# Softmax probabilities in two attention stages: transpose first, Exp in the eviction

### What is the reference?

```python
# first graph layer: 128 frames of 64 nodes, 8 heads of 16
scores = jnp.einsum('fnhd,fmhd->fhnm', q, k) / jnp.sqrt(jnp.asarray(D, x.dtype))
mask = (adj > 0)[None, None, :, :]
scores = jnp.where(mask, scores, jnp.asarray(-1000000000.0, x.dtype))
attn = jax.nn.softmax(scores, axis=-1)
t = jnp.einsum('fhnm,fmhd->fnhd', attn, v).reshape(F, N, C)
...
# attention: 128 sequences of 64 tokens, 4 query heads, 2 key heads of 32
scores = jnp.einsum('bhtd,bhsd->bhts', q, k) / jnp.sqrt(jnp.float32(HD))
scores = jnp.where(causal[None, None], scores, jnp.float32(-1e+30))
att = jax.nn.softmax(scores, axis=-1)
y = jnp.einsum('bhts,bhsd->bhtd', att, v)
```

### What does the change do?

The Exp in place on `s` is taken out of both stages, with its semaphore. TensorE transposes the raw differences as soon as VectorE has written them, and ScalarE's eviction of the transposed bank applies Exp with the scale instead of Copy. The order of all other steps is as before.

```diff
--- before.py
+++ after.py
@@ -350,9 +350,9 @@
 
         xn_ready = sig("xn_ready", PG)
         xT_ready, q_ready, k_ready = sig("xT_ready"), sig("q_ready", 4), sig("k_ready", 4)
-        v_ready, e_ready, pt_ready = sig("v_ready", 2), sig("e_ready", PG), sig("pt_ready", PG)
+        v_ready, pt_ready = sig("v_ready", 2), sig("pt_ready", PG)
         y1T_ready, hT_ready = sig("y1T_ready"), sig("hT_ready")
-        act_signals = [xn_ready, xT_ready, q_ready, k_ready, v_ready, e_ready, pt_ready, y1T_ready, hT_ready]
+        act_signals = [xn_ready, xT_ready, q_ready, k_ready, v_ready, pt_ready, y1T_ready, hT_ready]
 
         rs0_ready, rs1_ready, rs2_ready = sig("rs0_ready"), sig("rs1_ready"), sig("rs2_ready")
         y1m, y1_ready, y1b_ready = sig("y1m"), sig("y1_ready"), sig("y1b_ready")
@@ -485,7 +485,7 @@
                 def probs_T(i, p):
                     if not runs(i):
                         return
-                    pe.wait_ge(*e_ready.now(i, p))
+                    pe.wait_ge(*s_ready.now(i, p))
                     pe.wait_ge(*pt_ready.now(i, p - 1))
                     for hp in range(4):
                         ins = pe.transpose(bPT[:, 128 * hp:128 * hp + 128],
@@ -628,18 +628,12 @@
                         r = slice(64 * h2, 64 * h2 + 64)
                         act.activation(vs[b][r, :, :, h2, 0:D0], bv[r, :, :, :], ACT.Copy).then_inc(v_ready.sem, 1)
 
-                def exp(i, p):
-                    if not runs(i):
-                        return
-                    act.wait_ge(*s_ready.now(i, p))
-                    act.activation(s[:, p % 2, :, :], s[:, p % 2, :, :], ACT.Exp, scale=0.25).then_inc(e_ready.sem, 1)
-
                 def probs_T(i, p):
                     if not runs(i):
                         return
                     act.wait_ge(*pe_pt.now(i, p))
                     act.wait_ge(*pe_o.now(i, p - 2))
-                    act.activation(pt[:, p % 2, :, :].rearrange("m h n -> m (h n)"), bPT[:, :], ACT.Copy)\
+                    act.activation(pt[:, p % 2, :, :].rearrange("m h n -> m (h n)"), bPT[:, :], ACT.Exp, scale=0.25)\
                        .then_inc(pt_ready.sem, 1)
 
                 def ffn_T(i):
@@ -659,18 +653,14 @@
                     act.activation(hT[:, :], bF[:, :], ACT.Relu, bias=b1[:, 0:1]).then_inc(hT_ready.sem, 1)
 
                 def step(g, b):
-                    exp(g, 0)
                     ffn_h(g - 2)
                     head_xT(g + 1)
                     probs_T(g, 0)
                     head_q(g + 1, 1 - b)
-                    exp(g, 1)
                     probs_T(g, 1)
                     head_k(g + 1, 1 - b)
-                    exp(g, 2)
                     probs_T(g, 2)
                     head_v(g + 1, 1 - b)
-                    exp(g, 3)
                     probs_T(g, 3)
                     ffn_T(g - 1)
                     head_xn(g + 2)
@@ -1561,11 +1551,11 @@
     x2_ready, ms_ready = sig("x2_ready"), sig("ms_ready")
     dve_signals = [bn, part, vs_ready, inv_ready, in_ready, vn_ready, turned, r_ready, mx_ready, s_ready,
                    rc_ready, y_ready, x2_ready, ms_ready] + R.dve_signals
-    hT_ready, v_ready, e_ready, pt_ready = sig("hT_ready"), sig("v_ready", 4), sig("e_ready", 2), sig("pt_ready", 2)
+    hT_ready, v_ready, pt_ready = sig("hT_ready"), sig("v_ready", 4), sig("pt_ready", 2)
     q_ready, k_ready = sig("q_ready", 2), sig("k_ready", 2)
     yT_ready, fT_ready = sig("yT_ready"), sig("fT_ready")
     h_ready, sq_ready, flat_ready = sig("h_ready", PG), sig("sq_ready", PG), sig("flat_ready", PG)
-    act_signals = [hT_ready, v_ready, e_ready, pt_ready, q_ready, k_ready, yT_ready, fT_ready,
+    act_signals = [hT_ready, v_ready, pt_ready, q_ready, k_ready, yT_ready, fT_ready,
                    h_ready, sq_ready, flat_ready] + R.act_signals
     root_ready = sig("root_ready")
     pool_signals = [root_ready]
@@ -1686,7 +1676,7 @@
         def probs_T(i, u):
             if not runs(i):
                 return
-            pe.wait_ge(*e_ready.now(i, u))
+            pe.wait_ge(*s_ready.now(i, u))
             for n in range(4):
                 ins = pe.transpose(S_BANKS[u][:, 128 * n:128 * n + 128],
                                    s[:, u, n, :, :].rearrange("n k m -> n (k m)"), ident[:, :])
@@ -1808,19 +1798,12 @@
                 act.activation(k[:, :, n, :], bP1.rearrange("c (f n) -> c f n", f=FR), ACT.Copy,
                                scale=kvsel[:, n:n + 1]).then_inc(k_ready.sem, 1)
 
-        def exp(i, u):
-            if not runs(i):
-                return
-            act.wait_ge(*s_ready.now(i, u))
-            su = s[:, u, :, :, :].rearrange("n f k m -> n (f k m)")
-            act.activation(su, su, ACT.Exp, scale=float(D1) ** -0.5).then_inc(e_ready.sem, 1)
-
         def probs_T(i, u):
             if not runs(i):
                 return
             act.wait_ge(*pe_pt.now(i, u))
             act.wait_ge(*pe_o.before(i))
-            act.activation(pt[:, 4 * u:4 * u + 4, :].rearrange("m f n -> m (f n)"), S_BANKS[u][:, :], ACT.Copy)\
+            act.activation(pt[:, 4 * u:4 * u + 4, :].rearrange("m f n -> m (f n)"), S_BANKS[u][:, :], ACT.Exp, scale=float(D1) ** -0.5)\
                .then_inc(pt_ready.sem, 1)
 
         def out_T(i):
```

### Where does the old version spend its time?

How to read it: one execution, slowest core, us unless ns; L and a number is a source line. 1 busy time by engine, 2 the same in 40 slices (tenths; PEclk the granted TensorE clock), 3 DMA queues, 4 the chain that set the end, 5 groups by cost and what they waited for, 6 DMA issues and landing times. The chain is left out here.

```text
span 1492.9 us, 32014 instructions
## 1 busy us (share of the span) xinstructions
PE 1180.9 (79%) x8595; PEld 1004.2 (67%) x8595; DVE 1029.2 (69%) x3960; ACT 742.6 (50%) x1864; POOL 869.1 (58%) x742
## 2 busy tenths in 40 slices
PE   5888888767888772599999994666775089999996
PEld 3666656557878772488888883545554079989995
DVE  3788888999888874367777765667775435565554
ACT  5777777546676772133333331434443035555553
POOL 3466666552556777344444442245776748887887
PEclk9999999979898995799999997879777579999999
DMA  7300000000000111466666664233421225545553
GB/s 188 54 2 2 2 1 2 2 1 1 30 30 32 39 41 57 141 196 196 196 196 196 196 209 138 84 93 92 122 94 60 78 50 72 71 63 71 71 69 45
DMA packets 126249, 122.53 MB, mean 82 GB/s; under 512 B 16576, under 2 KB 108096, under 8 KB 126128
## 3 DMA queue, kind: packets, MB, share of 16 engines
q1 hardware_dynamic: 92720, 85.65, 20.4%
q0 software_dynamic: 32960, 35.36, 12.0%
q10 hardware_dynamic: 448, 0.10, 0.0%
HBM read 76.71 MB, written 44.34 MB: 81 GB/s over the span
## 5 line engine op out<-in xcount | busy, mean ns | idle before, releaser
L2866 POOL DMA_INDIRECT out<-m_yb,m_dsti x142 | 228.4, 1608 | 64.3 <-DVE m_yb L2966 26.9
L2160 POOL DMA_INDIRECT rows<-m_yb,m_dsti x135 | 129.2, 957 | 169.5 <-DVE m_dsti L2291 147.9
L1384 POOL DMA_INDIRECT dispatch<-g_flat,g1r_pos x128 | 129.4, 1011 | 76.0 <-issue 32.3
L2236 ACT ACTIVATE m_sg<-psum 128x256 f32<-128x256 f32 (+3 forms) x216 | 79.8, 370 | 178.7 <-PE psum L2189 174.8
L1126 POOL DMA_INDIRECT dispatch<-common_v,a1r_pos x128 | 129.3, 1010 | 54.3 <-issue 35.5
L2939 ACT ACTIVATE m_hT<-psum,m_w 128x256 f32<-128x256 f32 (+1 forms) x240 | 92.8, 447 | 100.7 <-PE psum L2893 99.8
L2189 PE MATMUL psum<-m_xT,m_w 128*128 128x256 f32 (+3 forms) x648 | 140.3, 366 | 0.7 <-ACT m_xT L2227 0.7
L2189 PEld LDWEIGHTS psum<-m_xT,m_w 128*128 128x128 f32 (+1 forms) x648 | 106.2, 178 | 18.3 <-ACT m_xT L2227 0.9
L2904 PE MATMUL psum<-m_w,m_hT 128*128 128x128 f32 x848 | 104.7, 275 | 3.1 <-DVE m_yb L2962 3.1
L2893 PE MATMUL psum<-m_xT,m_w 128*128 128x256 f32 (+1 forms) x480 | 104.9, 363 | 1.0 <-issue 0.8
L2904 PEld LDWEIGHTS psum<-m_w,m_hT 128*128 128x128 f32 x848 | 99.4, 192 | 3.7 <-issue 2.8
(11 more groups left out here) (316 smaller groups left out, 3219.4 us busy)
## 6 DMA issues: line engine op xcount, KB each, us to landing
m_w<-in_c_wall SPq DMA_DIRECT2D x54, 533.0 KB
ahead_w<-in_c_wall SPq DMA_DIRECT2D x18, 533.0 KB, 4.2
g1c_y<-rows SPq DMA_DIRECT2D x32, 256.0 KB, 3.4
m_xg<-dispatch SPq DMA_DIRECT2D x47, 132.0 KB
m_xg<-dispatch SPq DMA_DIRECT2D x46, 130.0 KB, 2.2
resident<-in_c_wall SPq DMA_DIRECT2D x8, 578.0 KB, 6.0
out<-x SPq DMA_DIRECT2D x16, 256.0 KB, 5.9
out<-m_yb,m_dsti POOLq DMA_INDIRECT x142, 3.3
```

What stands on the lines that cost most here:

```text
L1384: pool.indirect_dma_start(out=dest, out_offset=bass.IndirectOffsetOnAxis(ap=self.pos[t % 2][:, k, p:p + 1], axis=0), in_=flat[:, p, :], in ...
L2160: pool.indirect_dma_start(out=rows_out, out_offset=bass.IndirectOffsetOnAxis(ap=dsti[j][:, t:t + 1], axis=0), in_=yb[j][:, t, :], in_offse ...
L2236: act.activation(sg[j % 2][0:cn, k, 0:rows], up_banks[j % 2][k][0:cn, 0:rows], ACT.Silu)\
L2866: pool.indirect_dma_start(out=out_rows, out_offset=bass.IndirectOffsetOnAxis(ap=dsti[j][:, t:t + 1], axis=0), in_=yb[j][:, t, :], in_offse ...
```

### How long did it take before?

| | |
|---|---|
| time, median of 3 runs | 1493.25 us (1490.9 to 1496.06) |
| profiled execution, span | 1492.9 us |
| TensorE matmul busy | 1180.9 us (79%) |
| VectorE busy | 1029.2 us (69%) |
| ScalarE busy | 742.6 us (50%) |
| GpSimd busy | 869.1 us (58%) |
| first layer: starts of the first and last subtraction of the maximum | 19.7 and 297.0 us |
| attention: the same | 318.5 and 552.3 us |
| first layer: in-place Exp, 128x512 | 64 x 629 ns |
| attention: in-place Exp, 128x512 | 32 x 621 ns |

### What was expected?

The prediction took VectorE, the fullest engine, to bound the first layer, its idle time fed by waits through ScalarE's Exp. It summed 1493.25 - 17 (first layer) - 3 (attention) = 1473 us, from 1460 to 1487 us in 8 of 10 cases.

### Did it help?

The kernel now needs 1.5% less time.

The changed kernel takes 1471.82 us (median of 4 runs, 1470.08 to 1472.01) against 1494.24 us of the kernel before (median of 4, 1490.9 to 1496.06): ratio 0.9852, 95% interval 0.9837 to 0.9868, so 22.4 us faster. The forecast was 1473 us. The profiled execution spans 1468.3 us against 1492.9 us.

The account below looks back on a forecast made before the run.

Parts of the forecast that it names:

- The wait that ends last: First graph layer: TensorE stands before the transposes until ScalarE finishes the in-place Exp, 28.5 us in a 200 us stretch.
- detour: First layer: VectorE's idle time, waits of 11.0 and 5.7 us, is fed by the way through ScalarE's Exp.
- VectorE as the bound: First layer: VectorE is the fullest engine, 69.9 of 80 us; only its waits can be won before it is full.
- The size of the first layer: First graph layer: 17 us gained, three quarters of at most 23 us.
- the discount: First layer: only three quarters of VectorE's waits counted, since three in-order engines never lose all their waits; 17 us.
- the limit: First layer: VectorE's waits, 16.7 us in 200, scaled to the 277 us stage, allow at most 23 us.
- Attention: Attention stage: most of the 19.9 us of Exp removed comes out of ScalarE's slack; 3 us gained.
- The later stages: Stages after attention: they do not see the change; no gain or loss counted.

### Why was the prediction right, and where its terms were off?

The kernel went from 1494.2 to 1471.8 us. The main cause: in the first layer ScalarE and TensorE ran in a closed round. For three of the four pairs of a group ScalarE did the Exp behind the q, k or v evictions, stood 0.75 us while TensorE transposed what the Exp had just released, and evicted it; TensorE in turn stood for the Exp, 28.5 us in 200 us. Transposing the raw differences takes the Exp out of that round: a group of four pairs went from 17.61 to 15.82 us, and the last subtraction of the layer came at 271.0 instead of 297.0 us.

**The wait that ends last** was named rightly: TensorE before the transposes, held by ScalarE. With the change made in the first layer alone the kernel took 1470.2 us, the full gain. With ScalarE's Exp put back as idle work of the same length, waited for by nobody, it took 1471.5 us and a steady group 15.81 us, so the 40 us of ScalarE's time that the first layer saved were worth nothing in the steady groups, and 2.4 us at most in filling and emptying the pipeline. With the wait put back behind a 203 ns operation it took 1479.3 us and 16.32 us per group, so of the 1.8 us per group the wait is 0.5 and the length of the 629 ns Exp in that place 1.3.

**It is the place in the order.** In the kernel before, with every Exp kept and only moved ahead of the q, k and v evictions in ScalarE's order, the time was 1470.6 us, against 1471.4 us for the changed kernel beside it. The prediction did not see that the same gain lay in an order. It spoke of a detour; more exactly, ScalarE had nothing between the Exp and the eviction of what the Exp released.

**VectorE as the bound** was half right. In the kernel before, the stage was not held by its fullest engine: with the row maximum left out, 0.5 us less per pair on VectorE, the group stayed at 17.60 us. After the change VectorE does hold it: the same cut brings the group to 14.62 us, where TensorE is busy 176.0 of 180 us. So the argument "VectorE's idle time is what can be won" gave a sound limit for what comes after the change, though VectorE was not what held the kernel before. The Trainium skill, page "Perfetto Trace Analysis", section "Identifying the Most-Contended Engine", says to optimize first the engine that is busy for the largest share, with TensorE judged by its weight loads or its arithmetic instead of its busy time. Here the trace disagrees for the first layer of the kernel before: VectorE, at 87% from 60 to 260 us (TensorE's weight loads at 62%), was relieved and its steady groups did not move, while a reorder on ScalarE, at 73%, brought the layer's last subtraction forward by 24.5 us.

**The size of the first layer** was put at 17 us, and at 23 us at most; it was 26 us. Two terms were too small. The first is the discount: the forecast took three quarters of VectorE's two waits, 12.5 of 16.7 us in 200, because in-order engines would never lose all their waits. Both waits went from the list entirely, and the twelve groups behind the first three became 18.1 us shorter in 211.3, which is 17.1 us in 200 us. The second is the limit, scaled from the steady middle to the whole stage: at 16.7 us in 200 it allows the first three groups 4.1 us, and they went from 49.3 to 40.7 us, 8.6 us less. My reading is that a pair waits out more of the chain while the pipeline fills; no run took this apart.

**Attention** was put at a gain of 3 us, and its stretch between the first and last subtraction grew by 1 us (233.8 to 235.0 us). With the change in attention alone the kernel took 1494.7 us, no change: TensorE had no wait for the Exp in that stage's list before. With the change in the first layer alone attention took 237.0 us, so the growth is not its own change's doing. The nearness of 1473 to 1471.8 us is partly luck, for the two errors have opposite signs: -17 - 3 was forecast, -26 + 1 was found in the profiles, which end 24.6 us apart, and 22.4 us by the medians. What sets attention's 15.5 us per group in full was not settled; without the row maximum it shortened by 8 to 10 us, with the Exp in either place, so VectorE's work has a part in it.

**The later stages** did not change, as forecast: the end came 24.6 us earlier, attention's last subtraction 24.9 us.

### What carries over to other kernels?

Look at what an engine does between releasing another engine and needing its answer; an operation sequence "A releases B, A waits for B, A goes on" is a round that no busy share shows, and it can be broken by taking A's part out of the chain or, as cheaply, by putting other work of A between the two. When you take a limit from an engine's idle time, count the filling of the pipeline by itself: here the first three groups gained 2.5 to 3.1 us each and a steady group 1.8. Before moving work off the engine that caps the kernel, look at what the engine that receives it does to the first one.

### What did the runs show of the hardware?

Applying Exp while the PSUM bank is evicted cost ScalarE nothing over a copy: the 128x512 eviction of the first layer took 597 ns in the median with Exp and 597 ns as a copy.

VectorE and GpSimd slow each other on SBUF. Two stretches of the changed kernel show it (start, us, engine, operation):

```profile
80.06 1.42 DVE L737 TENSOR_TENSOR g_t<-g_t,g_xn 128x512 f32<-128x512 f32 x1
81.01 1.60 POOL L898 TENSOR_TENSOR g_u<-g_u,g_vecs 128x512 f32<-128x512 f32 x1
...
111.69 0.69 DVE L737 TENSOR_TENSOR g_t<-g_t,g_xn 128x512 f32<-128x512 f32 x1
...
115.20 1.27 POOL L898 TENSOR_TENSOR g_u<-g_u,g_vecs 128x512 f32<-128x512 f32 x1
```

VectorE's 128x512 sum of two SBUF tiles took 1420 ns in the median, beside GpSimd's elementwise operations, and 691 ns at the least, where none of them ran; GpSimd's operation beside it took 1.60 us instead of 1.27. VectorE's 128x128 normalisation took 340 ns, but up to 1437 ns when GpSimd's operations of about 1270 ns each were moved beside it. VectorE's 128x512 operations that read PSUM kept their 0.68 to 0.69 us beside the same GpSimd operations. The Trainium skill, page "Perfetto Trace Analysis", section "Optimizing Scalar/DVE Operations", says that GpSimd and VectorE share an SBUF read port and that moving work between the two may not help. The measured times agree that it may not help: 1.42 us per group moved to GpSimd left the first layer at 271.2 us in one order and lengthened it to 275.1 and 284.8 us in two others. Slower operations are not the whole reason, though: in the first of these orders VectorE's normalisation kept its 341 ns, and waits took the place of the work that had left.
